# The engines' loop over twelve batches written out in straight code

### Which function is being tuned?

```python
xn = layernorm(x)                                  # (16, 512, 128)
q, k, v = xn @ Wq.T, xn @ Wk.T, xn @ Wv.T          # 16, 4, 4 heads of 8
q, k = rope(q), rope(k)
probs = softmax(einsum("bthd,bshd->btsh", q, repeat(k, 4)) / sqrt(8), axis=2)
attn = einsum("btsh,bshd->bthd", probs, repeat(v, 4)).reshape(b, t, 128) @ Wo.T
gate, up = fp4(xn) @ fp4(w_gate).T, fp4(xn) @ fp4(w_up).T      # 352 wide
ffn = fp4(silu(gate) * up) @ fp4(w_down).T
out = x + attn + ffn
```

### What was edited?

The loop over the batches 1 to 12 goes. The bodies of all batches from -2 to 16 are written out one after the other on every engine, and every count waited for is a constant. With constants, `held` increments no semaphore, and the special cases of the first and last batches are decided as before.

```diff
         def iterate(eng, body, prepare=None):
-            for i in (-2, -1, 0):
+            for i in range(-2, NB + 1):
                 body(i, i % 2, stages(i))
                 if prepare and i == -2:
                     prepare()
-            with eng.Fori(0, (NB - 4) // 2) as j:
-                body(2 * j + 1, 1, "ABCFO")
-                body(2 * j + 2, 0, "ABCFO")
-            for i in range(NB - 3, NB + 1):
-                body(i, i % 2, stages(i))
```

### Where does the old version spend its time?

How to read it: one execution, slowest core, us unless ns; L and a number is a source line. 1 busy time by engine, 2 the same in 40 slices (tenths; PEclk the granted TensorE clock), 3 DMA queues, 4 the chain that set the end, 5 groups by cost and what they waited for, 6 DMA issues and landing times.

```text
span 1110.8 us, 22029 instructions
## 1 busy us (share of the span) xinstructions
PE 1025.9 (92%) x5161; PEld 364.9 (33%) x5161; DVE 873.1 (79%) x1193; ACT 704.5 (63%) x1384; POOL 680.6 (61%) x928
## 2 busy tenths in 40 slices
PE   2389999999999989999899999999899999999996
PEld 1023333333333333333233333333233333333332
DVE  6697998887979869797688978798697978988530
ACT  0006676766767656676666757676576767677693
POOL 5453758576575827757385775848467585846272
PEclk8568999999999989999899999999899999999998
DMA  6110111111011110101111010111101111110000
GB/s 228 57 43 34 43 46 38 50 30 64 19 56 41 43 47 26 58 28 51 44 32 63 24 58 30 46 51 37 52 21 52 39 47 52 39 48 12 12 13 31
DMA packets 33100, 50.12 MB, mean 45 GB/s; under 512 B 10624, under 2 KB 19072, under 8 KB 32960
## 3 DMA queue, kind: packets, MB, share of 16 engines
q1 hardware_dynamic: 32960, 48.61, 13.3%
HBM read 33.66 MB, written 12.58 MB: 42 GB/s over the span
## 4 chain that ended last, share of the span: by engine, by line
PE 57%; POOL 14%; DVE 12%; issue 11%; DMA 2%; POOLq 2%; ACT 2%; SPq 1%; DVEq 1%; ACTq 0%
PE cps L553 15%; PE scT L541 14%; PE sc L528 13%; DVE negm L751 6%; PE misc L518 4%; PE misc L493 4%; POOL qs L902 3%; DVE gt L778 2%; PE misc L501 2%; POOL qp L897 2%; POOL qs L914 2%; POOL xn L931 2%; POOL xn L933 2%; POOLq L303 1%; PE misc L507 1%
## 5 line engine op out<-in xcount | busy, mean ns | idle before, releaser
L751 DVE TENSOR_REDUCE negm<-sc 128x2 f32<-128x1024 f32 x512 | 607.1, 1211 | 125.7 <-PE sc L528 123.5
L654 ACT ACTIVATE probs<-scT 128x512 f32<-128x512 f32 x960 | 521.1, 594 | 241.1 <-PE scT L541 219.8
L528 PE MATMUL sc<-K,Q 72*128 72x512 bf16 x1024 | 357.6, 393 | 33.4 <-DMA K<-k_scr 24.3
L541 PE MATMUL scT<-Q,K 75*128 75x512 bf16 x960 | 370.1, 388 | 14.5 <-issue 12.2
L553 PE MATMUL cps<-probs,V 128*32 128x512 f32 x2048 | 276.4, 612 | 0.5 <-ACT probs L654 0.5
L541 PEld LDWEIGHTS scT<-Q,K 75*128 75x128 bf16 x960 | 94.5, 98 | 269.2 <-ACT probs L654 180.9
L528 PEld LDWEIGHTS sc<-K,Q 72*128 72x128 bf16 x1024 | 99.1, 99 | 153.1 <-DVE negm L751 52.2
L927 POOL TENSOR_TENSOR xn<-xn,xst 128x512 f32<-128x512 f32 x16 | 16.9, 1058 | 125.9 <-DVE xst L825 125.9
L931 POOL TENSOR_TENSOR hh<-hh,hmag 128x704 f32<-128x704 f32 x32 | 54.1, 1692 | 55.6 <-DVE hmag L710 55.4
L553 PEld LDWEIGHTS cps<-probs,V 128*32 128x32 f32 x2048 | 40.5, 108 | 107.0 <-ACT probs L654 93.5
L942 POOL TENSOR_TENSOR hh<-gt,up 128x352 f32<-128x352 f32 x64 | 59.5, 929 | 25.8 <-ACT up L635 23.8
(11 more groups left out here) (113 smaller groups left out, 1123.1 us busy)
## 6 DMA issues: line engine op xcount, KB each, us to landing
Q<-q_scr SPq DMA_DIRECT2D x64, 288.0 KB
q_scr<-qp SPq DMA_DIRECT2D x48, 128.0 KB
K<-k_scr SPq DMA_DIRECT2D x96, 48.0 KB
x_all<-x SPq DMA_DIRECT2D x16, 256.0 KB, 5.2
rep<-d_scr SPq DMA_DIRECT2D x16, 256.0 KB, 3.3
out<-ob SPq DMA_DIRECT2D x16, 256.0 KB, 2.1
k_scr<-kp SPq DMA_DIRECT2D x16, 96.0 KB, 1.8
ksin<-kk SPq DMA_DIRECT2D x16, 64.0 KB, 2.9
```

What stands on the lines that cost most here:

```text
L528: nc.tensor.matmul(sc[:, q % NS, :], Q[0:KC, par, h, t * P:t * P + P], K[0:KC, par, h // GH, :], start=True, stop=True).then_inc(s_sc, 1)
L541: nc.tensor.matmul(transposed(b, e), K[0:KM, par, g, c * P:c * P + P], Q[0:KM, par, GH * g + j, :], start=True, stop=True).then_inc(s_scT, 1)
L654: nc.scalar.activation(probs[:, e % NP, :], transposed(b, e), ACT.Exp, scale=SCALE).then_inc(s_exp, 1)
L751: nc.vector.tensor_reduce(negm[:, g, col:col + 2], sc[:, q % NS:q % NS + 2, :], AX.X, ALU.max, negate=True).then_inc(s_max, 1)
```

### What were the times without the change?

| | before |
|---|---|
| median of 3 runs (lowest to highest) | 1117.29 us (1114.76 to 1122.01) |
| span of the profiled execution | 1110.8 us |
| instructions in the profile | 22029 |
| TensorE matmuls, busy | 1025.9 us (92%) |
| VectorE, busy | 873.1 us (79%) |
| ScalarE, busy | 704.5 us (63%) |
| GpSimd, busy | 680.6 us (61%) |

### Did it help?

Faster: a run takes 3.2% less time than it did.

Straight code takes 1079.66 us (median of 4, 1079.43 to 1084.3) against 1116.6 us before (median of 4): a ratio of 0.9678, 95% interval 0.9645 to 0.9711, so 37 us or 3.3% faster.

What follows compares the result with a forecast made beforehand. TensorE was taken to bound the kernel; removing 12.2 us of issue stops and 9.4 us of lost clock, 21.6 us in all, takes 1117.3 to about 1096 us, range 1084 to 1112 us.

Steps and rivals of the forecast that it cites:

- The edges: At three of five loop edges TensorE stops for issue, 12.2 us, and low clock loses 9.4 us; both go.
- I count nothing: Register arithmetic and GpSimd's increments beside its waits: at most about 1 us a batch by the TensorE rows, counted as nothing.
- The code is fetched anew in every pass already: Instruction queues moved 1.51 MB, so loop code seems fetched anew every pass; straight code should move about as much.
- The way to the other side: Straight code outruns its fetch: twelve stops of 4.1 us and 3 us low clock, about 1180 us; over 1% slower: 0.07.

### Why was the prediction right in direction and too small?

The kernel became 37 us faster where 21.6 us were forecast, and 1079.66 us lies below the range of 1084 to 1112. The main cause is what was forecast, the edges of the loop on TensorE (its jumps back to the top): with that loop put back alone the kernel took 23.4 us more than straight code. The miss is mostly a second cause that the sum left at zero, a chain of steps on GpSimd that the loop made longer.

**The edges: right, and sized right.** The forecast took 12.2 us of stops at three of the five edges and 9.4 us of low clock behind them, 21.6 us. With the loop put back on TensorE alone the kernel took 1103.11 us, 23.4 us more than straight code, with three stops of 12.0 us in all. In each TensorE had done nothing for 3.6 us or more, and behind them it worked at a granted clock of 0.50, the 1.2 GHz level, for 5.0, 3.6 and 9.5 us, which loses 9.0 us. The three long edges cost 6.1, 6.5 and 8.1 us over a batch without an edge, 20.6 us, and the other two nothing. So both terms came out at the size that was forecast. What the forecast did not price are the two short edges of the kernel before, 1.3 and 1.5 us: there TensorE waited for ScalarE's exponentials (2.1 us in two waits), and ScalarE had not gone on for 2.6 and 2.8 us behind its own branch. With the loop on all engines but GpSimd such a wait was there again, with the loop on TensorE alone it was not; a loop on ScalarE alone was not run.

**"I count nothing" for registers and increments: this step failed.** The forecast saw that TensorE's idle time left up to about 1 us a batch for the register arithmetic and for GpSimd's increments beside its waits, and put it at zero without giving a reason. It was 1.03 us in each batch (62.88 against 61.85 us from one output projection to the next), 11.3 us in the trace. Most of it is GpSimd: with the loop put back on GpSimd alone the kernel took 1089.44 us, 9.8 us more than straight code; with GpSimd alone made straight, batches without an edge fell from 62.88 to about 62.13 us. GpSimd is busy for only 61% of the span, but it works through a chain of short dependent steps, and the last one is what TensorE's transpose of the row maxima waits for. Before, the chain took 9.22 us and TensorE waited about 1.1 us for it in each batch; in straight code it takes 7.52 us and is ready 0.77 us early. The row that says so was in the trace of before: thirteen waits of that transpose for GpSimd, 14.3 us, of which straight code keeps one of 1.6 us. Had the 12.7 us been added, the forecast would have been near 1083 us.

**"The code is fetched anew in every pass already": wrong in part.** The forecast took it from the bytes of the instruction queues and expected straight code to move about as much; it moved 0.99 MB in place of 1.51. The instruction queue whose packets follow TensorE's loop moved no packet at all in two of the six passes of the kernel before, and the edges into these two are the short ones. With the loop on TensorE lengthened to four batches both edges were long, 6.1 and 4.4 us over a batch without an edge, and packets moved in every pass; the kernel took 1092.22 us. In four traces with a loop on TensorE all 12 edges with packets were long, with 3.3 to 5.1 us in TensorE's branch itself, and all 5 without were short, with 0.22 to 0.25 us in the branch. This fits an edge that stops when the code at its target is no longer loaded; it rests on what goes together at 17 edges, for the fetch itself was not varied apart from the length of the code. What decides which edges find their code, three of five in one kernel and four of five in another, stays open. The Trainium skill, "Runtime: NRT & Kernel Launch", section "Instruction fetch mechanics", says that instruction memory is refilled in blocks of 16 KiB and that a taken branch whose target is not in the current window of two pages has to wait for a fetch. The trace agrees on the blocks (0.72 MB in 44 packets, 16.4 KB each) and on the stop at the 12 edges with packets, but not on the window: a pass of two batches moves nine packets where it fetches, and 5 edges back to the top of such a pass moved no packet and made no stop.

**The way to the other side, straight code outrunning its fetch: did not happen.** In straight code TensorE's matmuls show one wait for issue, of 0.3 us, while one packet arrives about every 24 us. The Trainium skill, in the same section, calls the cost of crossing from one block to the next mostly hidden, and this trace agrees.

**What is left.** The loops on TensorE alone and on GpSimd alone cost 23.4 and 9.8 us, 33.2 of the 37 us. The first includes about 0.15 us a batch between the edges, probably TensorE's register counts. In the traces the two make 22.4 and 8.7 us of the 34.5 us between the output projections of the first and the thirteenth batch, and the two short edges of the kernel before, which neither loop alone brings back, make 2.7 us. No run put these alone, and the remaining us or so was not taken apart.

### What carries over to other kernels?

Price a hardware loop per engine. On the engine that sets the pace, count the stop at each edge and the low clock behind it, and look at whether the instruction queue moves packets there. On the others, look for chains of short dependent steps that end in a wait of the busy engine, for there a tenth or two of a us per step adds up, whatever that engine's busy share. And an idle time of 1 us a batch on a saturated engine is a term of the sum as soon as a row names who is waited for.

### What did the runs show of the hardware that was not expected?

An edge of a loop can cost TensorE nothing: with the loop on TensorE alone two of five did. No packet moved on TensorE's instruction queue at these edges nor in the passes behind them, though nine packets of 16 KB move in a pass of the kernel before that does fetch; with four batches to a pass, some fifteen packets in the second, packets moved at both edges.

A long stop of another engine at its edge need not reach TensorE either. With the loop on GpSimd alone GpSimd stood for 2.8 to 3.1 us at each edge, and the batches with an edge were no longer than those without.

An increment of a semaphore beside a wait opened gaps of 0.18 us and more between dependent steps on GpSimd that follow each other after about 0.1 us in straight code. Twelve batches of them cost the kernel nothing that the medians show (1079.67 against 1079.66 us), because the chain had 0.77 us to spare and was late by little: 0.15 us a batch in the trace. The same gaps together with register counts cost about 0.75 us a batch.
